# Rows of two successive 512 KB loads laid side by side in memory

**Profile.** The page is one execution under the profiler, slowest core; times in us unless marked ns, Lnnn a source line. Parts: engine busy times, 40 slices in busy tenths (PEclk is TensorE's granted clock), DMA queues, the critical chain, the costliest instruction groups (busy, mean ns, idle before and its releaser), DMA issues.

```text
span 443.5 us, 7467 instructions; the slowest of 8 cores (439.0 to 443.5 us)
## 1 busy us (share of the span) xinstructions
PE 427.4 (96%) x1898; PEld 331.8 (75%) x1898; DVE 361.2 (81%) x511; ACT 355.3 (80%) x448; POOL 0.8 (0%) x8
## 2 busy tenths in 40 slices
PE   1999999999999999999999999999999999999997
PEld 1545547778888878888887787878878787887886
DVE  1545646898899998999979999999999879798421
ACT  3555747789999989999998899998999989699220
POOL 0000000000000000000000000000000000000000
PEclk9999999999999999999999999999999999999999
DMA  7999999999999999999898969999999999993000
GB/s 207 324 309 345 316 337 331 337 322 335 327 313 337 328 321 316 303 330 343 292 300 280 302 244 304 320 342 323 340 321 330 346 338 313 336 328 154 1 1 24
DMA packets 36184, 128.82 MB, mean 290 GB/s; under 512 B 4272, under 2 KB 4784, under 8 KB 36144
## 3 DMA queue, kind: packets, MB, share of 16 engines
q1 hardware_dynamic: 36144, 128.35, 88.0%
HBM read 128.07 MB, written 0.26 MB: 289 GB/s over the span
## 4 chain that ended last, share of the span: by engine, by line
PE 83%; DMA 10%; DVE 3%; ACT 2%; issue 1%; DVEq 0%; SPq 0%; ACTq 0%
PE ps L868 21%; PE ps L862 20%; PE ps L863 20%; DMA raw<-adj_nat 9%; PE ps L855 8%; PE ps L840 6%; PE ps L883 3%; PE ps L800 2%; PE ps L912 2%; DMA x<-x_in 1%; ACT own L573 1%; ACT hi L653 1%; DVE lo_slot L786 1%; DVE own L774 0%; DVE node_hi L786 0%
## 5 line engine op out<-in xcount | busy, mean ns | idle before, releaser
L653 ACT ACTIVATE hi<-raw 128x1024 fp32r<-128x1024 f32 x212 | 217.4, 1051 | 38.5 <-DMA raw<-adj_nat 19.9
L862 PE MATMUL ps<-hi,s_hi 128*128 128x512 f32 x240 | 99.0, 413 | 0.0
L863 PE MATMUL ps<-hi,s_lo 128*128 128x512 f32 x240 | 93.7, 391 | 0.0
L786 DVE TENSOR_TENSOR lo_slot<-raw,hi 128x1024 fp32r<-128x1024 f32 x72 | 87.8, 1219 | 5.7 <-ACT hi L653 4.5
L862 PE MATMUL ps<-hi,node_hi 128*128 128x512 f32 x214 | 88.0, 411 | 0.6 <-ACT hi L653 0.6
L863 PE MATMUL ps<-hi,node_lo 128*128 128x512 f32 x214 | 83.5, 390 | 0.0
L863 PEld LDWEIGHTS ps<-hi,s_lo 128*128 128x128 f32 x240 | 45.2, 188 | 10.2 <-issue 1.7
L862 PEld LDWEIGHTS ps<-hi,s_hi 128*128 128x128 f32 x240 | 45.1, 188 | 10.2 <-issue 1.7
L862 PEld LDWEIGHTS ps<-hi,node_hi 128*128 128x128 f32 x214 | 40.2, 188 | 13.5 <-issue 6.0
L786 DVE TENSOR_TENSOR node_lo<-raw,hi 128x1024 fp32r<-128x1024 f32 x35 | 42.7, 1219 | 9.1 <-PE ps L868 7.7
L786 DVE TENSOR_TENSOR s_hi<-raw,hi 128x1024 fp32r<-128x1024 f32 x34 | 41.5, 1221 | 9.0 <-ACT hi L653 8.4
(11 more groups left out here) (78 smaller groups left out, 534.2 us busy)
## 6 DMA issues: line engine op xcount, KB each, us to landing
raw<-adj_nat SPq DMA_DIRECT2D x128, 512.0 KB, 10.5
raw<-adj_t SPq DMA_DIRECT2D x112, 512.0 KB, 7.8
x<-x_in SPq DMA_DIRECT2D x3, 512.0 KB, 14.1
x<-x_in SPq DMA_DIRECT2D x2, 256.0 KB, 5.9
out<-x SPq DMA_DIRECT2D x2, 128.0 KB, 1.7
w_sb<-w_in SPq DMA_DIRECT2D x1, 64.0 KB, 6.8
b_sb<-b_in SPq DMA_DIRECT2D x1, 64.0 KB, 9.2
ev_sb<-evals SPq DMA_DIRECT2D x1, 16.0 KB, 11.1
```

The costliest lines, as they stand in the source:

```text
L653: nc.scalar.activation(hi_of(u), source(u), ACT.Copy).then_inc(hi_done, 1)
L786: nc.vector.tensor_tensor(lo_of(u), source(u), hi_of(u).bitcast(F32), ALU.subtract).then_inc(lo_done, 1)
L862: nc.tensor.matmul(ps[:, bank, :], still_hi[:, tile, :], moving, start=first, stop=False)
L863: nc.tensor.matmul(ps[:, bank, :], still_lo[:, tile, :], moving, start=False, stop=False)
```

**Old kernel.**

| What | Value |
|---|---|
| time, median of three runs | 445.58 us (445.02 to 447.02) |
| the profiled execution: its own time, and the span of its slowest core | 445.1 us, 443.5 us |
| spans of the eight cores | 439.0 to 443.5 us |
| granted TensorE clock of the cores | 0.999 to 1.000 |
| busy on the slowest core: TensorE, VectorE, ScalarE | 427.4, 361.2, 355.3 us |
| bytes moved, mean rate over the span | 128.82 MB, 290 GB/s |
| share of the chain that ended last: TensorE, DMA | 83%, 10% |

**Task.**

```python
def _L0_gnn_ref(x, evals, evecs, t):
    t_eff = jnp.clip(t[0], 1e-08, None)
    x_spec = jnp.einsum('nk,nc->kc', evecs, x)
    coefs = jnp.exp(-evals * t_eff)[:, None]
    return jnp.einsum('nk,kc->nc', evecs, coefs * x_spec)

def _L1_gnn_ref(z, dist_matrix, W, B):
    msg = z @ W + B
    sens = jnp.exp(-(1.0 / dist_matrix - 1.0) ** 2 / 0.5)
    weights = jnp.where(dist_matrix < 1.0, sens, 0.0)
    return weights @ msg

# x is 4096 x 128, adj 4096 x 4096, both float32
h = jnp.maximum(_layernorm(x, axis=-1), 0.0)
x = x + _L0_gnn_ref(h, L0_gnn_evals, adj, L0_gnn_t)
h = jnp.maximum(_layernorm(x, axis=-1), 0.0)
x = x + _L1_gnn_ref(h, adj, L1_gnn_W, L1_gnn_B)
```

**Patch.** The host puts the units in the order in which they are loaded, and stores each two of them row by row beside each other: row 0 of the first, row 0 of the second, row 1 of the first, and so on. A load still takes one unit into one buffer; in memory its 128 rows of 4 KB begin 8 KB apart.

```diff
+PAIR = 2
+NAT_UNITS = [unit[2:] for unit in UNITS if unit[0] == SPECTRUM]
+T_UNITS = [unit[1:] for unit in UNITS if unit[0] == DIFFUSE and unit[1] > 0]
+def side_by_side(units):
+
+    return np.ascontiguousarray(units.reshape(-1, PAIR, P, UNIT).swapaxes(1, 2))
 def build_program():
-    adj_nat = nc.dram_tensor("adj_nat", [STRIPS, TILES, P, UNIT], F32, kind="ExternalInput").ap()
-    adj_t = nc.dram_tensor("adj_t", [LAST, GROUPS, P, UNIT], F32, kind="ExternalInput").ap()
+    adj_nat = nc.dram_tensor("adj_nat", [len(NAT_UNITS) // PAIR, P, PAIR, UNIT], F32, kind="ExternalInput").ap()
+    adj_t = nc.dram_tensor("adj_t", [len(T_UNITS) // PAIR, P, PAIR, UNIT], F32, kind="ExternalInput").ap()
                 if kind == SPECTRUM:
-                    src = adj_nat[UNITS[u][3], UNITS[u][2]]
+                    at = NAT_UNITS.index(UNITS[u][2:])
+                    src = adj_nat[at // PAIR, :, at % PAIR]
                 else:
-                    src = adj_t[UNITS[u][1] - 1, UNITS[u][2]]
+                    at = T_UNITS.index(UNITS[u][1:])
+                    src = adj_t[at // PAIR, :, at % PAIR]
                 sp.dma_start(raw_of(u), src).then_inc(raw_here[n % RAW], 16)
-        nat = a.reshape(TILES, P, STRIPS, UNIT).transpose(2, 0, 1, 3)
+        nat = a.reshape(TILES, P, STRIPS, UNIT)
+        nat = np.stack([nat[i, :, q] for i, q in NAT_UNITS])
+        turned = np.stack([turned[m - 1, g] for m, g in T_UNITS])
-            "adj_nat": np.ascontiguousarray(nat),
-            "adj_t": np.ascontiguousarray(turned),
+            "adj_nat": side_by_side(nat),
+            "adj_t": side_by_side(turned),
```

**Outcome.** Slower: a run takes 3.0% more time than it did.

The changed kernel took 458.61 us (median of four runs, 457.58 to 460.63), the kernel before beside it 446.13 us (445.02 to 447.02). The ratio is 1.0299, with a 95% interval of 1.0276 to 1.0321: slower by 3%, or about 12.5 us. The profiled execution took 458.26 us, with a span of 456.7 us on its slowest core; the granted TensorE clock of the cores is 0.995 to 1.000, and 1.000 on that core. Not only the slowest core got slower: as a mean of the four runs and eight cores, a core's span is 453.3 us, where the kernel before has 441.8 us (19 executions beside the first experiments).

The account below looks back on a forecast made before the run. It took loads to bound the kernel until about 88 us and TensorE behind that. An unchanged rate made the sum zero, hence 445.7 us, range 442.5 to 454 us; a 3% better rate would give 1.2 us.

Parts of the forecast that it names:

- The rate stays: Loads: memory delivers at an unchanged rate, since 4 KB rows are long runs and neighbouring loads share a megabyte; chance 0.55.
- the prediction's own sum: Load stream at a worse rate: 125.8 MB take 399 us at 315 GB/s instead of 385 us at 327, kernel about 460 us.
- Two things bound the kernel: Until about 88 us load transfers, 40.8 us together; behind that TensorE, with loads at 327 GB/s and about one per cent margin.
- The strongest way to a slower kernel: Rows every 8 KB meet more often in the same part of memory; rate 315 GB/s, kernel about 460 us; slower: 0.29.

**Why the prediction was wrong.**

**The cause.** The loss is that of a load whose rows of 4 KB begin every 8 KB. With each unit alone, its rows 8 KB apart and nothing read between them, the kernel took 457.0 us against 445.5 us before; with rows 12 KB apart, and everything else the same, it took 443.7 us; with four units side by side, so 16 KB apart, 457.9 us; with the new order of units and the rows following one another, 446.1 us. So the time hangs on the distance between the rows of one load: 4 and 12 KB are fast, 8 and 16 KB cost about 12 us each. Neither a gap as such nor the order matters, and two loads need not share a megabyte for it. Whether sharing adds to it stays open: as a mean over the cores, the span is 450.4 us with units alone and 453.3 us with pairs, against 441.8 us before. The distance between the starts of successive loads changed along with that of the rows and was not tried alone; but it differs among the three slow layouts (1 MB for units alone, 4 KB within a pair or within four) and the time hardly does. Why 8 and 16 KB are slow and 12 KB is fast was not seen: the traces show only that a few packets are held up longer (1.6% over 800 ns with 8 KB side by side, 1.5% with 8 KB alone and with 16 KB, 1.1% before, 0.7% with 12 KB).

**The rate stays, since rows of 4 KB are long runs and neighbouring loads share the megabyte: this step failed.** The rate fell instead: the mean packet of 4 KB went from 199.1 to 204.6 ns, and the stream of loads from a mean of 313 to 304 GB/s. The first reason asked the wrong thing: the length of a row was unchanged, and the number of packets and their median time too (159 ns in both kernels), but where the rows of one load lie against each other decided how many packets were held up (1.6% instead of 1.1% took over 800 ns). The second reason, that neighbouring loads share the megabyte, was no help: with the partner the kernel took 458.6 us and without it 457.0 us (ratios of 1.0299 and 1.0278 to the kernel before, with intervals that overlap). The trace of the kernel before could not show a pitch that it didn't have, so it gave no ground for an unchanged rate. The forecast of 445.7 us had a range to 454 us, which left out the 460 us that the prediction's own sum gave for a lower rate.

**Two things bound the kernel, loads until about 88 us and TensorE behind that, there with a margin of about one per cent: this held in part.** Behind 300 us there was hardly a margin, as the step says: ScalarE's waits for the loads of adj_t rose from 1.8 to 7.1 us as a mean of the cores, and two stretches of transfers (10.77 and 14.73 us) came into the slowest core's chain of waits, which from 300 to 400 us had held TensorE alone. Between 200 and 280 us the margin was far more than one per cent: the DMA engines of the kernel before were busy for 0.91 and 0.87 of the time, since loads waited for buffers.

**The strongest way to a slower kernel is that rows every 8 KB lower the rate to 315 GB/s, which gives about 460 us: this was the right way, and that its time came so near is partly luck, since its sum was not right in its parts.** That the rows then meet more often in the same part of memory is shown by no run; the runs show that the rate fell and that more packets took long. The 315 GB/s were the author's estimate. The sum took 385 us at 327 GB/s for the stream of loads before and 399 us at 315 GB/s after. The 125.8 MB landed between the first issue at 1.5 us and 404.0 us before, and 415.0 us after, a mean of 313 GB/s and 304 GB/s: the kernel before was already under the 315 GB/s, and the last load came 11.0 us later, for 14 in the sum. (The rest of the 12.5 us is that the cores lie further apart: in the profiled executions the slowest span is 3.9 us over the mean of the cores instead of 2.0 us.) Nor did the rate fall evenly. In the first sixteen loads 5.4 us were lost, from load 45 to load 150 only 0.9 us, from 150 to 180 another 3.0 us. The rate counted above all while the ring was being filled, in the first sixteen loads; where TensorE set the pace (busy for 40.00 of 40 us from 120 to 160 us before), nearly nothing was lost: from load 45 to load 150 the stream took 173.9 instead of 173.0 us.

**Larger pitches.** With units alone, 4 KB more per row took the loss away: 457.0 us with rows every 8 KB and 443.7 us with rows every 12 KB. With four units side by side, so rows every 16 KB, it was no larger (457.9 us). No larger distance was run.

**What to carry to other kernels.**

The rate of this kernel's loads hung on how their rows lie in memory, though the packets, bytes and order were the same (305 instead of 333 GB/s from 15 to 45 us): rows of 4 KB beginning every 8 or 16 KB cost it 3%, rows following one another or beginning every 12 KB nothing. So where two tensors have to lie side by side, try 4 KB of empty space behind each pair of rows and measure that (here 12 KB was run with units alone, not with pairs); and where an engine waits for loads, as ScalarE does here (20.2 us in the kernel before as a mean of the cores), hold any new layout for a risk until it is timed. Read the loss by load: compare when the n-th load lands in both traces, and look at the stretches in which the ring is being filled, not at the mean rate.

**What the runs showed of the hardware that was not expected.**

Rows every 12 KB were a little faster than rows that follow one another: 443.67 against 445.45 us, ratio 0.9952 (0.9928 to 0.9976), with 0.7% instead of 1.1% of the packets over 800 ns. The mean packet is the same, though (199.0 against 199.1 ns), so where the 2 us come from is open.

The shape in which a load is described seems to cost far more than the pitch. With the same 512 KB from a source given as 16 blocks of 8 rows, instead of 128 rows, the kernel took 550.3 us with the blocks 64 KB apart and about 533 us with them 36 KB apart, against 445.4 us; the median packet of 4 KB took 252 and 251 ns instead of 159, and on the slowest core loads landed after 18 us instead of 8 to 10. In both, the blocks of a load also don't follow one another, but gaps of 8 KB between single rows had cost nothing (443.7 us). Which engine takes which rows in that shape, and whether the SBUF side is what slows the packets, was not tried.
